# Softmax attention in one transformer layer: a third score bank, the denominators of a half in one visit, their reciprocals through 32x32 transposes

## The edit

The change touches attention_stage only. The scores get three PSUM banks instead of two, and the bank of the sums becomes one turn in this ring. The denominators of a half are now made in one visit of TensorE, of the full width of 512 columns for each group, right behind the weigh of the step that comes three after the half's last. In the causal stage the groups have four key tiles instead of two. Weigh moves from after the second head to after the third. GpSimd adds the four heads in one instruction, and it takes over the multiplication of the outputs, 512 columns wide. VectorE no longer inverts 512 columns: it transposes the sums in blocks of 32x32, which leaves one number of 32 equal ones in each block, inverts 16 columns, and transposes them back. ScalarE copies no sums. The probs ring has ten places, five for the first tiles of groups and five for the rest. The units of row maxima are put behind the first and the second head (before: the first and the third), by a plan that leaves room for what VectorE does in a step.

```diff
-    PR = 6 if causal else 8
-    LAG = 3
-    TURN_BANK = 2
-    PE_TURN_HEAD = 2 if causal else 3
-    TURN, TURN_HEAD = NS - LAG, 2
-    if causal:
-        groups = [(k, 2, 2, k + 3) for k in range(0, NS, 2)]
-    else:
-        assert KT == 8
-        groups = [(h * KT + k, *g) for h in range(HALVES) for k, g in
-                  ((0, (3, 3, h * KT + 4)), (3, (3, 3, h * KT + 7)), (6, (2, 2, h * KT + 10)))]
-    summing = [[((at + c) // NS, g, c) for g, (_, _, parts, at) in enumerate(groups) for c in range(parts)
-                if (at + c) % NS == k] for k in range(NS)]
-    group_of = [next(g for g, (first, length, _, _) in enumerate(groups) if first <= k < first + length)
-                for k in range(NS)]
-    additions = lambda g: sum(length - 1 for _, length, _, _ in groups[:g + 1])
-    parts_to = lambda g: sum(parts for _, _, parts, _ in groups[:g + 1])
-    ADDITIONS, PARTS = additions(len(groups)), parts_to(len(groups))
-    COPY = groups[-1][3] + groups[-1][2] - 1
-    PIECES = 4 if causal else 8
-    CH = TOK // PIECES
-    copy_steps = [last_step[h] + COPY - (NS - 1) for h in range(HALVES)]
-    norm_steps = []
+    TURN, TURN_HEAD, PE_TURN_HEAD, TURN_BANK = NS - 3, 2, 2 if causal else 3, 2
+    groups = ([(0, 4), (4, 4), (8, 4)] if causal else
+              [(0, 3), (3, 3), (6, 2), (8, 3), (11, 3), (14, 2)])
+    firsts = [k for k, _ in groups]
+    rests = [k for k in range(NS) if k not in firsts]
+    group_of = [max(g for g, k0 in enumerate(firsts) if k0 <= k) for k in range(NS)]
+    firsts_of = {h: [k for k in firsts if steps[k][0] == h] for h in range(HALVES)}
+    sum_at = {h: last_step[h] + 3 for h in range(HALVES)}
+    VISIT_HEAD = 2
+    NF, NR = 5, 5
+    def home(n, k):
+        if k in firsts:
+            return (n * len(firsts) + firsts.index(k)) % NF
+        return NF + (n * len(rests) + rests.index(k)) % NR
+    BANKS = 3
+    turns = [("scores", b) for b in range(HG)]
+    for n in range(N):
+        for k in range(NS):
+            for j in range(HG):
+                if n * NBLOCKS + (k + 1) * HG + j < N * NBLOCKS:
+                    turns.append(("scores", n * NBLOCKS + (k + 1) * HG + j))
+                if j == VISIT_HEAD:
+                    turns += [("sums", (n - sum_at[h] // NS) * HALVES + h) for h in range(HALVES)
+                              if sum_at[h] % NS == k and n >= sum_at[h] // NS]
+    turns.append(("sums", N * HALVES - 1))
+    turn_of = {what: r for r, what in enumerate(turns)}
+    bank_at = lambda what, number: turn_of[what, number] % BANKS
+    START = TURN * HG + TURN_HEAD
+    busy = [0.0] * NS
+    busy[TURN] += 0.6
     for h in range(HALVES):
-        at, norm_steps_h = copy_steps[h] + 1, []
-        for c in range(PIECES):
-            at += at % NS == TURN
-            norm_steps_h.append(at)
-            at = min(at + 1, copy_steps[h] + 8)
-        norm_steps.append(norm_steps_h)
-    FIRST_LATE = norm_steps[0][-1] // NS
-    assert SETS * NS % PR == 0 and NBLOCKS % 2 == 0
-    START = TURN * HG + TURN_HEAD
+        busy[(last_step[h] + 1) % NS] += 0.7
+        busy[(sum_at[h] + 1) % NS] += 1.7
     free = []
     for at in range(NBLOCKS):
         k, j = divmod((START + at) % NBLOCKS, HG)
-        free.append(150 + TOK - steps[k][2] if j in (0, 2) else 0)
+        step_us = 0.3 + 6.2 * (TOK - steps[k][2]) / TOK * (0.5 if causal else 0.5)
+        free.append(max(0.1, step_us - busy[k]) / 2 if j in (0, 1) else 0)
     place, acc = [], 0.0
-    unit_size = [0.3 + ((u % KT) + 1 if causal else KT) for u in range(UNITS)]
+    unit_size = [0.15 + 0.133 * ((u % KT) + 1 if causal else KT) for u in range(UNITS)]
...
-        probs = sb("probs", [P, PR, HG, TOK])
+        probs = sb("probs", [P, NF + NR, HG, TOK])
         ones = sb("ones", [P, DH])
         neg_max = sb("neg_max", [P, UNITS])
         max_hi = sb("max_hi", [UNITS, P], F32R)
         max_lo = sb("max_lo", [UNITS, P], F32R)
-        sums = sb("sums", [P, HALVES, TOK])
+        turned_sums = sb("turned_sums", [P, TOK])
+        inverse = sb("inverse", [P, TOK // 32])
         outs = sb("outs", [P, HALVES, TOK])
         nat = ctx.enter_context(nc.psum_tensor(tag + "nat", [P, 4, 512], F32))
-        st_ps = ctx.enter_context(nc.psum_tensor(tag + "st", [P, 2, 512], F32))
+        st_ps = ctx.enter_context(nc.psum_tensor(tag + "st", [P, BANKS, 512], F32))
         pv_ps = ctx.enter_context(nc.psum_tensor(tag + "pv", [P, 512], F32))
-        sum_ps = ctx.enter_context(nc.psum_tensor(tag + "sum", [P, 512], F32))
...
-                def body(n, m, p):
-                    for g, (k, length, _, _) in enumerate(groups):
-                        for more in range(1, length):
-                            done = n * ADDITIONS + additions(g) - length + more
-                            first = steps[k + more][2]
-                            pool.wait_ge(exped, n * NBLOCKS + (k + more + 1) * HG)
-                            if more == 1:
-                                pool.wait_ge(weighed, n * NS + k + 1)
-                            else:
-                                pool.wait_ge(added, done)
-                            for j in range(HG):
-                                here, there = (probs[:, (p * NS + i) % PR, j, first:TOK] for i in (k, k + more))
-                                last = pool.tensor_tensor(here, here, there, ALU.add)
-                            last.then_inc(added, 1)
-                schedule(pool, body)
+                def add(n, k):
+                    k0, _ = groups[group_of[k]]
+                    before = n * len(rests) + rests.index(k)
+                    first = steps[k][2]
+                    pool.wait_ge(exped, n * NBLOCKS + (k + 1) * HG)
+                    if k == k0 + 1:
+                        pool.wait_ge(weighed, n * NS + k0 + 1)
+                    else:
+                        pool.wait_ge(added, before)
+                    into = probs[:, home(n, k0), :, first:TOK]
+                    pool.tensor_tensor(into, into, probs[:, home(n, k), :, first:TOK], ALU.add).then_inc(added, 1)
+                def normalise(n, h):
+                    pool.wait_ge(spread, n * HALVES + h + 1)
+                    pool.wait_ge(outs_copied, n * HALVES + h + 1)
+                    pool.tensor_tensor(outs[:, h, :], outs[:, h, :], turned_sums[:], ALU.mult).then_inc(normalised, 1)
+                for n in range(N):
+                    for k in range(NS):
+                        for h in range(HALVES):
+                            back, at = divmod(sum_at[h] + 3, NS)
+                            if at == k and n >= back:
+                                normalise(n - back, h)
+                        if k in rests:
+                            add(n, k)
+                normalise(N - 1, HALVES - 1)
...
-                def normalise(n, h, c):
-                    cols = slice(c * CH, (c + 1) * CH)
-                    done = (n * HALVES + h) * PIECES + c
-                    if c == 0:
-                        dve.wait_ge(sums_copied, n * HALVES + h + 1)
-                        dve.wait_ge(outs_copied, n * HALVES + h + 1)
-                    dve.reciprocal(sums[:, h, cols], sums[:, h, cols]).then_inc(inverted, 1)
+                def invert(n, h):
+                    done = n * HALVES + h
+                    dve.wait_ge(summed, done + 1)
+                    if done >= 1:
+                        dve.wait_ge(normalised, done)
+                    dve.transpose(turned_sums[:], st_ps[:, bank_at("sums", done), :]).then_inc(sums_turned, 1)
+                    dve.wait_ge(sums_turned, done + 1)
+                    dve.reciprocal(inverse[:], turned_sums[:].rearrange("p (b i) -> p b i", i=32)[:, :, 0]).then_inc(inverted, 1)
                     dve.wait_ge(inverted, done + 1)
-                    dve.tensor_tensor(outs[:, h, cols], outs[:, h, cols], sums[:, h, cols],
-                                      ALU.mult).then_inc(normalised, 1)
+                    dve.transpose(turned_sums[:], inverse[:].unsqueeze(2).to_broadcast([P, TOK // 32, 32])).then_inc(spread, 1)
...
-                    for k, (h, t, _) in enumerate(steps):
+                for n in range(N):
+                    for k in range(NS):
+                        for h in range(HALVES):
+                            back, at = divmod(last_step[h] + 1, NS)
+                            if at == k and n >= back:
+                                copy_outs(n - back, h)
+                            back, at = divmod(sum_at[h] + 1, NS)
+                            if at == k and n >= back:
+                                invert(n - back, h)
...
-                            if k == last_step[h] and j == HG // 2:
-                                copy_outs(n, h)
...
-                def exponentials(n, p, k):
-                    first = steps[k][2]
-                    for j in range(HG):
-                        blk = k * HG + j
-                        act.wait_ge(st_ready, n * NBLOCKS + blk + 1)
```

(175 more changed lines are left out.)

54 lines of the change are left out of this document (22 added, 32 removed).

## The program it belongs to

```python
scores = jnp.einsum('bhqd,bhkd->bhqk', q, kh) / jnp.sqrt(jnp.float32(D))
scores = jnp.where(allowed_pos[None, None], scores, NEG)
scores = jnp.where(causal[None, None], -jnp.inf, scores)
p = jax.nn.softmax(scores, axis=-1)
out = jnp.einsum('bhqk,bhkd->bhqd', p, vh)
# cross attention: the same with M = 1024 keys of the context, without masks
```

## Baseline

| | before |
|---|---|
| median of 3 runs | 3511.44 us |
| lowest, highest | 3510.78, 3516.57 us |
| profiled execution | 3514.42 us |
| span of its profile | 3512.6 us |
| granted TensorE clock, mean over the span | 0.955 |
| TensorE busy | 3273.4 us (93%) |
| VectorE busy | 2113.1 us (60%) |
| GpSimd busy | 1827.6 us (52%) |
| ScalarE busy | 1325.8 us (38%) |

### One profiled run, no edit

One profiled execution on the slowest core, in us unless ns is written; L12 is line 12 of the kernel. 1 busy time (PEld: TensorE's weight loads), 2 busy tenths in 40 slices (PEclk: granted clock), 3 DMA queues, 4 the chain that ended last, 5 costly groups with the idle time before them and its releaser, 6 DMA issues. The chain is left out here.

```text
span 3512.6 us, 47942 instructions
## 1 busy us (share of the span) xinstructions
PE 3273.4 (93%) x18570; PEld 2064.1 (59%) x18570; DVE 2113.1 (60%) x2949; ACT 1325.8 (38%) x2369; POOL 1827.6 (52%) x1552
## 2 busy tenths in 40 slices
PE   7979997999999996979999999999967599999999
PEld 6857884455555545754444444444436488888887
DVE  4436545777777766757899999999848511111110
ACT  2112221555555552222666666666642221111111
POOL 3124333444444455644888888888876452222222
PEclk9979996999999998986999999999988799999999
DMA  6535547244444404535242424232027631111110
GB/s 198 180 120 188 184 153 166 65 89 91 98 97 97 98 14 177 209 138 115 57 86 53 94 52 91 52 87 60 14 96 255 237 98 48 48 44 48 44 46 24
DMA packets 211635, 361.07 MB, mean 103 GB/s; under 512 B 16312, under 2 KB 92600, under 8 KB 207312
## 3 DMA queue, kind: packets, MB, share of 16 engines
q1 hardware_dynamic: 211408, 358.01, 35.7%
HBM read 214.20 MB, written 142.61 MB: 102 GB/s over the span
## 5 line engine op out<-in xcount | busy, mean ns | idle before, releaser
L965 POOL TENSOR_TENSOR e_probs<-e_probs 128x512 f32<-128x512 f32 x640 | 800.5, 1283 | 197.7 <-ACT e_probs L1055 188.5
L1055 ACT ACTIVATE e_probs<-e_st 128x512 f32<-128x512 f32 x1024 | 605.7, 597 | 392.8 <-PE e_st L1123 347.9
L988 DVE TENSOR_REDUCE e_neg_max<-e_nat 128x1 f32<-128x1024 f32 x512 | 614.8, 1215 | 66.5 <-PE e_nat L1101 66.5
L965 POOL TENSOR_TENSOR b_probs<-b_probs 128x128 f32<-128x128 f32 (+2 forms) x384 | 341.9, 922 | 408.9 <-ACT b_probs L1055 408.9
L1055 ACT ACTIVATE b_probs<-b_st 128x512 f32<-128x512 f32 (+3 forms) x768 | 367.2, 491 | 401.5 <-PE b_st L1127 312.4
L988 DVE TENSOR_REDUCE b_neg_max<-b_nat 128x1 f32<-128x128 f32 (+7 forms) x512 | 369.3, 751 | 169.5 <-PE b_nat L1105 166.3
L1123 PE MATMUL e_st<-e_qs,e_ks 99*128 99x512 f32 x1024 | 459.4, 455 | 0.9 <-ACT e_probs L1055 0.5
L1354 DVE CAST m_hid_hi<-m_hid 128x512 fp32r<-128x512 f32 x128 | 58.7, 459 | 600.8 <-ACT m_hid L1306 600.8
L1333 POOL TENSOR_TENSOR m_hid_lo<-m_hid,m_hid_hi 128x512 fp32r<-128x512 f32 x128 | 165.1, 1290 | 463.3 <-DVE m_hid_hi L1354 463.3
L1123 PEld LDWEIGHTS e_st<-e_qs,e_ks 99*128 99x128 f32 x1024 | 190.9, 188 | 324.2 <-ACT e_probs L1055 227.7
L1101 PE MATMUL e_nat<-e_ks,e_qs 96*128 96x512 f32 x1024 | 347.2, 424 | 16.5 <-DMA e_ks<-ck_hi 12.3
(11 more groups left out here) (195 smaller groups left out, 5786.9 us busy)
## 6 DMA issues: line engine op xcount, KB each, us to landing
b_qs<-sq_hi SPq DMA_DIRECT2D x30, 512.0 KB, 7.3
b_ks<-sk_hi SPq DMA_DIRECT2D x30, 512.0 KB, 14.2
e_qs<-cq_hi SPq DMA_DIRECT2D x30, 512.0 KB, 6.9
e_ks<-ck_hi SPq DMA_DIRECT2D x30, 512.0 KB, 14.6
d_x<-in_ctx SPq DMA_DIRECT2D x8, 1024.0 KB, 6.2
ck_hi<-d_part_hi SPq DMA_DIRECT2D x32, 256.0 KB, 6.3
ck_lo<-d_part_lo SPq DMA_DIRECT2D x32, 256.0 KB, 6.3
cv<-d_tok_out SPq DMA_DIRECT2D x32, 256.0 KB, 5.8
```

What stands on the lines that cost most here:

```text
L965: last = pool.tensor_tensor(here, here, there, ALU.add)
L988: dve.tensor_reduce(neg_max[:, u:u + 1], nat[:, bank_of[u]:bank_of[u] + banks, 0:keys // banks], AX.XY, ALU.max, negate=True).then_inc(max ...
L1055: act.activation(probs[:, (p * NS + k) % PR, j, first:TOK], st_ps[:, blk % 2, first:TOK], ACT.Exp).then_inc(exped, 1)
```

## Timing with the edit

New time over old: 0.9718, so faster.

The changed kernel takes 3413.93 us (median; 3412.48 to 3417.59) against 3513.5 us before: a ratio of 0.9718, 95% interval 0.9701 to 0.9735. That is 99.6 us less, where 3378 us, 135 us less, had been forecast. The profiled execution has a span of 3415.8 us at a mean granted clock of 0.953. All times are medians, and of the ten executions of the kernel with a full reciprocal (the last experiment) one took 4383.09 us at a granted clock of 0.65 and is left out, which makes its median 3513.8 instead of 3514.91 us.

What follows compares the result with a forecast made beforehand. TensorE was taken to bound both attention stages. Savings of 90 us in the cross attention and 94 in the causal stage, together 184, less about 50 for new waits, gave 3378 us, between 3330 and 3440.

Steps and rivals of the forecast that it cites:

- That TensorE sets the pace in both stages: Both attention stages: TensorE is busy 100 of 100 us at full clock, VectorE 93.87, GpSimd 85.04, ScalarE 64.81.
- The price of a visit, 0.14 us of its own and 0.21 us around it: TensorE's visits in column groups: each costs 0.14 us before any column, and 0.21 us in the full matmuls around it.
- The sums behind a visit: Groups of 512 columns behind a weigh add 0.86 us each: six a cross round, 5.2 us; three a causal round, 2.6.
- The sum, 184 us without new waits and 50 us for them: Both stages: 90 us saved in cross attention and 94 in causal, together 184, less about 50 for new waits.
- the reserve for waits: TensorE waiting for VectorE to empty the sums' bank and reduce bunched maxima: some 1.5 us a round, about 50 us.
- 5.6 us a round forecast for the cross attention: Cross attention: 16 sum visits fewer save 10.8 us a round, six added groups cost 5.2; 90 us in 16 rounds.
- 5.9 for the causal one: Causal stage: 12 visits fewer save 8.5 us a round, three added groups cost 2.6; net 5.9, or 94 us.
- That what leaves VectorE is off the path and only makes room: Both stages: work taken from VectorE (and ScalarE) was claimed off the path, only making room; no time was given.
- GpSimd as a cap: Cross attention: GpSimd takes at most 53.9 us a round against TensorE's new 54.5; can cap the gain, hardly turn it.
- The way to end slower, 3530 us through more than 0.4 us of waiting in every step: Starved ScalarE, late GpSimd additions and maxima make TensorE wait over 0.4 us in 448 steps: about 3530 us; slower 0.05.

Runs made afterwards that it cites:

- the last experiment: The changed kernel with the sums inverted by one full reciprocal of all 512 columns, without the transposes: 3513.8 us, ratio 0.9999.

## Looking back

### Why the prediction was right in direction and range, and where it missed

The main cause of the 99.6 us is that TensorE goes into column groups once a key tile instead of twice. With the multiplication by the values cut again into two visits, over the same columns, and otherwise as in the changed kernel but that the sums stand behind the second visit, the kernel took 3570.5 us, 156.6 more than the changed kernel's 3413.9. A steady round of the cross attention grew from 57.0 to 62.47 us and one of the causal attention from 42.57 to 46.23, which is 146 us in 16 rounds. Another 18.4 came from one stretch at the start of the causal stage, where the granted clock stayed at 0.50 until about 647 us instead of 610. That run had the third bank and the light VectorE and still took 56 us more than the kernel before on the same chip, so that these two without the merged visits gain nothing.

Nor do the merged visits alone. Put into the kernel before with nothing else changed, they gave 3527.6 us, against 3516.9 for the kernel before on the same chip. The changed kernel with two banks for scores and sums together took 3559.6 us, and with one reciprocal of all 512 columns instead of the two transposes and the short one 3513.8. Each of these runs lost the whole gain, so the losses don't add up to shares of it. But the last two are not quite the ways of before, when the sums had a third bank to themselves and were inverted in pieces of 64 or 128 columns; neither was run beside the merged visits.

**That TensorE sets the pace in both stages: right.** The round shrank by what TensorE was spared, less its waits: from 60.36 to 57.0 us in the cross attention, from 45.78 to 42.6 in the causal one. The two stages gave 98.8 us between their first and last rounds, and the rest of the program nothing.

**The price of a visit, 0.14 us of its own and 0.21 us around it: right in the cross attention, too high in the causal one.** Two visits of 256 columns in a step instead of one of 512 lengthened a cross step from 3.06 to 3.41 us, and a round by 0.34 us a visit. In the causal attention it was 0.305, as a score that ends with the addition of a mask loses less beside a visit: 0.14 us around it instead of 0.21, in 8 of 12 steps. The Trainium skill, in TensorEngine Tiling (Array Packing), section Tiling Modes, Key Properties, says that changing the tiling mode drains the engine; the trace fits that, with matmuls on both sides of a visit that take longer. The sums behind a visit took 2.57 us for three groups, where 3 x 0.86 = 2.58 had been forecast.

**The sum, 184 us without new waits and 50 us for them: the reserve for waits was too small.** Of 5.6 us a round forecast for the cross attention 3.4 came, and of 5.9 for the causal one 3.2. The missing 2.2 us of the cross attention are waits, and of the missing 2.7 us of the causal one 2.1 are; the other 0.6 is the price of a visit beside a mask. So waits took 2.2 and 2.1 us a round where the forecast put 1.5, and it named the right causes: the bank of the sums and bunched units of maxima. In the cross attention the wait is seen whole: three steps of a round hold three units of row maxima (one unit is the scores of one head and 128 queries, which VectorE reduces), and each such step is 0.9 to 1.0 us longer than its matmuls, with VectorE as the releaser. The kernel before had none as long, with two units in nearly every step. With the plan of before, which spreads the units evenly over the steps, the kernel took 3392.6 us, so that 21 us of the missing 36 were the plan's. It didn't return all, as one step of three units stayed and the step in which the maxima are transposed then waited. In the causal round the trace shows some 2.7 us of waits (1.3 for bunched maxima, 1.0 ahead of their transposition, 0.4 for the bank of the sums) against 0.6 before.

**That what leaves VectorE is off the path and only makes room: this step was wrong as it stood.** In the changed kernel one reciprocal of 512 columns, 3.35 us against 1.68 for the two transposes and the short reciprocal, cost 100 us. VectorE had room for it on average, with 74.08 us busy in 100. But the reductions of the row maxima behind the reciprocal started only when it ended, and TensorE ran out of banks for the next maxima: the step behind the sums went from 3.06 to 5.16 us. Right after that wait the granted clock fell to 0.50 for 3.4 us, once in nearly every cross round, which is about 1.5 of the 4.4 us that the round lost. So the length of VectorE's single instructions counts, and not only its total. Whether short pieces, as before, would have cost the gain as well no run shows.

**The third bank was given no price: this was left out.** It was counted neither as a gain nor as a condition. One long visit leaves ScalarE without scores, and with two banks for scores and sums TensorE then waits for exponentials: 3.33 us a step instead of 3.06. A step with the sums takes 6.10 instead of 5.18, and a cross round 4.8 us more. Of these, 1.8 us are the sums', which had a bank of their own before. Two short visits had spread ScalarE's work evenly, so that the kernel before showed almost no such wait.

**GpSimd as a cap: it didn't bind.** The additions of four heads in one instruction took 4.59 us instead of 4 x 1.283 = 5.13, so that it needs 10 x 4.59 + 2 x 1.28 = 48.5 us of a 57.0 us round. In 600 us of the cross attention no engine waits for it; only the last sums of the stages do, 6.5 and 6.8 us. The GPSIMD Engine Reference of the Trainium skill, section 3.1, Elementwise — side-by-side cycle accounting, gives 4.497 us for an addition of 2048 fp32 elements; the 4.588 us of the trace agree within about 2%.

**The way to end slower, 3530 us through more than 0.4 us of waiting in every step: not met.** Longer visits that starve ScalarE were to bring it. That mechanism is real: with two banks for scores and sums a plain step was 0.27 us longer. With three banks a plain step had no wait.

### What to carry to other kernels

Where matmuls in column groups alternate with full ones, count the visits: each costs a fixed time (0.30 to 0.34 us here) beside its columns, and work that can wait is best put behind a visit that must be made anyway. A longer visit starves the engine that drains PSUM, so look whether the ring needs one more bank; here it came from letting the sums, which are rare, take a turn in the ring of the scores. An engine with room on average can still hold up the pacing one by a single long instruction: look at what stands behind it in its queue, not at its share, and keep short work spread evenly over the steps. Before a total is taken as proof of a price, compare steady rounds and the granted clock: 18 us of the 157 here were one stretch at half clock.

### What the runs showed of the hardware

- A reciprocal on VectorE costs by the column: 0.54 us for 64, 0.94 for 128 and 3.35 for 512, or 6.3 us in a thousand, while a transposition in 32x32 blocks of 512 columns takes 0.71 us and a copy of them out of PSUM 0.69. Where 32 partitions hold the same number, two transposes and a reciprocal of 16 columns (0.25 us) take 1.68 us in all, half the time.
- GpSimd spends some 0.18 us on each addition beside its elements: 4 x 1.283 us became 4.59 as one instruction.
- TensorE's granted clock fell from 1.00 to 0.50 (2.4 to 1.2 GHz) for 3.4 us after a wait of 1.30 us for VectorE, in the run with the full reciprocal. In the same run it stayed at 1.00 through a step with waits of up to 1.56 us.
- A visit in four column groups costs 0.14 us beside its columns and slows the full matmuls around it by 0.21 us, or by 0.14 where they end with a small bf16 mask.
